# A selective scan over 16 units a pair: ten units' drives made on the matrix engine, in a new order

## The chip, the core and the metric

The kernel runs on one NeuronCore of a Trainium2 chip. The metric is the device time of one execution in microseconds (us); the median of three runs before the change is 3546.38 us (3542.87 to 3549.61).

The engines are called PE (matrix products, results into PSUM), DVE (vectors; the only one here that runs the recurrence), ACT (one-input functions), POOL (vectors, from SBUF only) and SP (issues the DMAs). Each works through its own list of instructions in order; semaphores tie the lists together.

## What is computed

The program is a small audio network: a tokenizer, a Mamba block, a mixture of experts, attention and a second mixture. The change touches only the scan of the Mamba block, which is in the reference:

```python
def step(h, inp):
    dt_t, B_t, C_t, u_t = inp
    dA = jnp.exp(dt_t[..., None] * A)
    h = dA * h + (dt_t * u_t)[..., None] * B_t[:, None, :]
    y = jnp.einsum('bds,bs->bd', h, C_t)
    return (h, y)
...
_, ys = jax.lax.scan(step, h0, (T(dt), T(Bm), T(Cm), T(u)))
y = jnp.swapaxes(ys, 0, 1) + D_param * u
y = y * _silu(z)
return jnp.einsum('ble,de->bld', y, out_proj_w)
```

There are 64 sequences of 248 steps, 256 channels and 16 states of each channel.

## The kernel before

`scan` (L785) takes the sequences two by two: 32 **pairs** of 2 x 248 = 496 columns. A pair's work is cut into 16 **units**, one for each **place** p = 0 to 15 of the order in which all engines take them. A unit is two states times 64 channels on the 128 partitions, and two **quarters** j of the channels beside each other (2 x 496 columns); the two units with the same two states and the other channels form a **couple** (L808). Couples share the rows of B and C of their two states, `bc[o]` (L827).

For a unit the work is:

- **decay**, exp(dt A): ACT, two instructions (`feed`, L1074). Units at even places write the PSUM banks `decay_ps`, those at odd places the SBUF tiles `decay_sb`; there is one set of each, so a unit waits for the scans of the unit two places before (L1080).
- **drive**, (dt u) B: made in one of three ways. At the odd places (`PE_DRIVES`, L800) PE multiplies the transposed dt u by diagonal matrices of B, `diag`, into the one buffer `drive_ps` (`make_drive`, L1019, 32 matmul records a unit), quarter by quarter after the scans that read the buffer before (L1027). ACT lays these diagonals ahead, eight a couple, two a step (`lay`, L1092; `lay_two`, L1101), from columns of B that a DMA brings number by number into `bT` (`load_columns`, L891). At places 6 and 14 POOL multiplies (L1228). At the other six DVE does (L1169), from rows of B that ACT copies to PSUM once a couple (`keep_b`, L1066).
- **scan**: DVE, one instruction a quarter (L1197).
- **part**, h times C: POOL, one instruction (`weigh`, L1238). `state` and `part` have DEPTH = 4 buffers, so the scan at place p waits for the part of p - 4 (L1191), and the part for the sum of p - 4 (L1244).
- **sum** over the states: PE, four matmul records into `y_ps` (`add_up`, L981).

Once a pair: POOL makes dt u of the next pair after its part of place 4 (`step_times_input`, L1223, L1253), as soon as the loads of `inner` and `steps` have landed; PE transposes it (L1007); DVE multiplies the finished sum by the gate after its place 2 (L1214); ACT starts the next sum (L1106); PE projects the gated sum (L990).

SP's list (`pair`, L932, and the refills, L952) goes in order too. After each couple's last part it asks for that couple's rows for the next pair; the last of these (L922) waits for the part of place 15. Right behind it, with no wait that is still open by then, stand the eight DMAs of the B columns (L944), then `inner` and `steps` (L945, L883), then the rest. PE's list is written out in L1036 to L1051: the drives are made LAG = 5 places ahead, each ahead of the sum at its place.

Of the kernel before, what the change touches and what calls it, by code (L numbers as in the profile page):

```python
# [11 lines left out]
P = 128  # L12
# [456 lines left out]
PAIR = 2 * L  # L469
# [315 lines left out]
def scan(nc, io, spill, rates, mixed, ident):  # L785
# [11 lines left out]
    EARLY = 3  # L797
    ORDER = [m // 2 + (m % 2) * (STATES // 4) for m in range(STATES // 2)]
    POOL_DRIVES = (6, 14)
    PE_DRIVES = tuple(range(1, PLACES, 2))  # L800
    DVE_DRIVES = [p for p in range(PLACES) if p not in POOL_DRIVES + PE_DRIVES]
    NDVE, NPOOL, NPE = len(DVE_DRIVES), len(POOL_DRIVES), len(PE_DRIVES)
    COUPLES = NPE // 2
    LAYS = 2 * BLOCKS
    LAG = 5
    FIRST_PE = STATES // 2

    def couple(p):  # L808

        return (p // 4) * 2 + p % 2  # L810

    def half_of(p):

        return p % 4 // 2

    with Scope(nc, "scan") as sc:
# [9 lines left out]

        bc = [sc.sb(f"bc{o}", [P, 2, PAIR]) for o in range(len(ORDER))]  # L827
        drive = [sc.sb(f"drive{r}", [P, 2, PAIR]) for r in range(2)]
# [6 lines left out]
        decay = [bank[:, 0:PAIR].rearrange("p (b t) -> p b t", b=2) for bank in decay_ps]  # L835
        decay_sb = [sc.sb(f"decay_sb{j}", [P, PAIR]) for j in quarters]
        kept_decay = [tile[:, :].rearrange("p (b t) -> p b t", b=2) for tile in decay_sb]
        y_ps = sc.ctx.enter_context(nc.psum_tensor("scan.y_ps", [P, KH, 512], F32))
# [9 lines left out]
            [sc.sem(f"{n}{s}") for s in slots] for n in ("ins_in", "gates_in", "twice_dt_in", "twice_dtu_in", "bT_in", "out_sent"))  # L848
        bc_in = [sc.sem(f"bc_in{o}") for o in range(len(ORDER))]
        dtu_ready, b_kept, decay_ready, driven, pool_driven, scanned, parted, summed = (  # L850
# [14 lines left out]
        with nc.Block() as block:  # L865
            @block.sync
            def _(sp):
# [39 lines left out]
                def load_rates(t, s, o):  # L907

                    for i in range(2):
                        n = 2 * ORDER[o] + i  # L910
                        if o % 2:
                            sp.dma_start(bc[o][lanes[i], 1, :],
                                         rates[bass.ds(number(t, s), 1), n, 1, :].broadcast_to([D, PAIR])
                                         ).then_inc(bc_in[o], 16)
                        else:
                            sp.dma_start(bc[o][lanes[i], :, :].rearrange("p x c -> p (x c)"),
                                         rates[bass.ds(number(t, s), 1), n:n + 1].rearrange("a n x c -> (a n) (x c)")
                                         .broadcast_to([D, 2 * PAIR])).then_inc(bc_in[o], 16)

                def refill(t, s, o):  # L920

                    sp.wait_ge(parted, counted(t, s, o // 2 * 4 + 2 + o % 2) + 1)  # L922

                    sp.sem_inc(asked, 1)
                    load_rates(*job_after(t, s), o)
# [6 lines left out]
                def pair(t, s):  # L932
# [18 lines left out]
                    if not final:  # L951
                        for o in range(len(ORDER)):  # L952
                            if o == 2:
                                spread_dtu(*job_after(t, s))
                                if not is_job(t, s, 0):
                                    store(*job_before(t, s))
                            refill(t, s, o)
                    else:
                        store(*job_before(t, s))

                load(0, 0)
                load_columns(0, 0)
                for o in range(len(ORDER)):
                    load_rates(0, 0, o)
                    if o == 1:
                        spread_dtu(0, 0)
# [10 lines left out]
            def _(pe):  # L977
# [3 lines left out]
                def add_up(t, s, p):  # L981

                    pe.wait_ge(parted, counted(t, s, p) + 1)
                    pe.sem_inc(seen, 1)
                    for j in quarters:
                        last = pe.matmul(y_ps[lanes[j], half_of(p), 0:PAIR], fold[:, :], part[p % DEPTH][:, j, :],  # L986
                                         start=False, stop=(p in (PLACES - 3, PLACES - 1)), skip_group_check=True)
                    last.then_inc(summed, 1)
# [30 lines left out]
                def make_drive(t, s, p):  # L1019

                    x = PE_DRIVES.index(p)
                    w, k = x // 2, x % 2
                    pe.wait_ge(laid, (number(t, s) * COUPLES + w + 1) * LAYS)
                    if x == 0:
                        pe.wait_ge(turned_kept, (number(t, s) + 1) * KH)
                    for j in quarters:
                        pe.wait_ge(scanned, scans(counted(t, s, p) - 2, j))  # L1027
                        pe.sem_inc(seen, 1)
# [7 lines left out]
                def pair(t, s):  # L1036
                    final = is_job(t, s, PAIRS - 1)
                    if not is_job(t, s, 0):
                        project(*job_before(t, s))
                    make_drive(t, s, LAG)  # L1040
                    pe.wait_ge(y_ready, (number(t, s) + 1) * KH)
                    for p in range(PLACES):
                        if p and p + LAG in PE_DRIVES:
                            make_drive(t, s, p + LAG)
                        if p == PLACES - 3 and not final:
                            make_drive(*job_after(t, s), 1)
                        add_up(t, s, p)
                        if p in (5, 8) and not final:
                            turn(*job_after(t, s), p // 8)
# [10 lines left out]
            def _(act):  # L1060
# [5 lines left out]
                def keep_b(t, s, m):  # L1066

                    act.wait_ge(bc_in[2 * m], (number(t, s) + 1) * 32)
                    before = sum(p < 4 * m for p in DVE_DRIVES)
                    if m or not is_job(t, s, 0):  # L1070
                        act.wait_ge(driven, number(t, s) * NDVE + before)
                    act.activation(b_ps[:, 0:PAIR], bc[2 * m][:, 0, :], ACT.Copy).then_inc(b_kept, 1)

                def feed(t, s, p):  # L1074

                    n = 2 * ORDER[couple(p)]
                    for j in quarters:
                        dt = twice_dt[s][:, half_of(p), j, :].rearrange("p (b t) -> p b t", b=2)
                        q = 2 * half_of(p) + j
                        act.wait_ge(scanned, scans(counted(t, s, p) - 2, j))  # L1080
                        act.activation((kept_decay if p in PE_DRIVES else decay)[j][:, :, 1:L], dt[:, :, 1:L], ACT.Exp,  # L1081
                                       scale=a_neg[:, q, n:n + 1]).then_inc(decay_ready, 1)
# [38 lines left out]
                def pair(t, s):  # L1121
                    first, final = is_job(t, s, 0), is_job(t, s, PAIRS - 1)
                    act.wait_ge(twice_dt_in[s], t * 64 + 64)
                    for p in range(PLACES):
                        feed(t, s, p)
                        if p < LAG and first:
                            for step in range(LAG - 1 + 2 * p, LAG + 1 + 2 * p if p < LAG - 1 else PLACES):
                                lay_two(t, s, step)
                        elif p < LAG:
                            lay_two(t, s, p - LAG + PLACES)  # L1130
                        elif not final:
                            lay_two(*job_after(t, s), p - LAG)
                        if p % 4 == 2 and p < PLACES - 2:
                            keep_b(t, s, p // 4 + 1)
                        if p == PLACES - 2 and not final:
# [10 lines left out]
                start_sum(0, 0)  # L1146
                for step in range(LAG - 1):
                    lay_two(0, 0, step)
# [4 lines left out]
            def _(dve):  # L1153
                for j in quarters:
                    dve.memset(decay[j][:, :, 0:1], 0.0).then_inc(zeroed, 1)
                    dve.memset(kept_decay[j][:, :, 0:1], 0.0).then_inc(zeroed, 1)
                dve.wait_ge(zeroed, 4)

# [10 lines left out]
                def make_drive(t, s, p):  # L1169

                    if p not in DVE_DRIVES:
                        return
                    dve.wait_ge(b_kept, number(t, s) * (len(ORDER) // 2) + p // 4 + 1)
                    dve.wait_ge(twice_dtu_in[s], t * 64 + 64)
                    dve.tensor_tensor(drive[p // 2 % 2][:, :, :], over_tiles(b_ps[:, 0:PAIR], 2),  # L1175
                                      twice_dtu[s][:, half_of(p), :, :], ALU.mult).then_inc(driven, 1)

                def run(t, s, p):
# [7 lines left out]
                    else:  # L1186
                        dve.wait_ge(driven, number(t, s) * NDVE + DVE_DRIVES.index(p) + 1)
                        source = drive[p // 2 % 2]
                    if p >= DEPTH or not is_job(t, s, 0):

                        dve.wait_ge(parted, count - DEPTH + 1)  # L1191
                    for j in quarters:
                        dve.wait_ge(decay_ready, count * 2 + j + 1)
                        if p in PE_DRIVES:
                            dve.wait_ge(pe_driven, (number(t, s) * NPE + PE_DRIVES.index(p)) * 2 + j + 1)
                        factor = decay_sb[j] if p in PE_DRIVES else decay_ps[j]
                        dve.tensor_tensor_scan(state[p % DEPTH][:, j, :], factor[:, 0:PAIR], source[:, j, 0:PAIR], 0.0,  # L1197
# [1566 lines left out]
```

## Time and profile before

| | |
|---|---|
| median of three runs | 3546.38 us (3542.87 to 3549.61) |
| profiled execution | 3546.25 us, span 3543.7 us, mean clock of PE 0.934 of full speed |
| busy over the span | PE 84%, DVE 71%, POOL 58%, ACT 59% |
| the scan | from 527 to 1928 us; 32 pairs of about 42.8 us |

The page of a profile gives busy time by engine, the span in 40 slices, the DMA queues, the chain that ended last and the costliest groups of instructions. The timeline lists the instructions of one engine in order of time, neighbours of one kind merged (x3 is three of them), with the idle time before them and what ended it. A stretch's row gives the busy time of each engine in it. Instructions on DVE, ACT and POOL overlap their neighbours by about 0.1 us, so a duration is read best from one start to the next.

### The profile page before, as it was taken

What the parts mean: (1) busy time and instruction counts of PE and PEld (TensorE: products, weight loads), DVE (VectorE), ACT (ScalarE), POOL (GpSimd) and SP (SyncE); (2) the same over time, 40 slices, a digit from 0 to 9 for tenths busy, and PEclk for the clock granted to TensorE, in tenths of its full rate; (3) what the DMA queues carried; (4) which work ended last, traced back from release to release, by engine and by line L of the source; (5) the groups of instructions that cost most, each with busy time, mean ns of one, the idle gap of its engine ahead of it and who ended that gap; (6) DMA issues with size and microseconds to landing.
All of it is one profiled execution on the core that took longest, in us unless ns stands there. A gap on an engine that the chain in (4) does not pass through costs nothing. (4 is left out here: it accounts for less than half of the span.)

```text
span 3543.7 us, 87507 instructions
## 1 busy us (share of the span) xinstructions
PE 2968.0 (84%) x26826; PEld 1908.4 (54%) x26826; DVE 2504.9 (71%) x3668; ACT 2079.9 (59%) x4428; POOL 2053.7 (58%) x1279
## 2 busy tenths in 40 slices
PE   8968956778787777878775976999798985999999
PEld 4546644445444444544443764666576863555555
DVE  2447758999999999999996874444453355555665
ACT  2237867788788887888884753444343453343443
POOL 2228877999999999999997531222110121222222
PEclk9979978999999999999998967999898976999999
DMA  2225548666666666666662420101101123333332
GB/s 87 76 82 207 212 176 182 162 154 153 160 153 153 160 153 156 164 160 163 160 159 64 129 72 20 25 25 26 29 24 31 44 62 70 75 74 74 74 74 51
DMA packets 353388, 378.86 MB, mean 107 GB/s; under 512 B 192907, under 2 KB 310029, under 8 KB 349197
## 3 DMA queue, kind: packets, MB, share of 16 engines
q1 hardware_dynamic: 353292, 377.67, 41.7%
q8 instruction: 51, 0.84, 0.1%
q14 instruction: 45, 0.36, 0.0%
HBM read 261.21 MB, written 79.74 MB: 96 GB/s over the span
## 5 line engine op out<-in xcount | busy, mean ns | idle before, releaser
L1245 POOL TENSOR_TENSOR scan.part<-scan.state,scan.bc 128x992 f32<-128x992 f32 x512 | 1156.5, 2289 | 20.1 <-DVE scan.state L1197 19.5
L1031 PE MATMUL scan.drive_ps<-scan.diag,scan.dtuT 124*64 124x124 f32 x8192 | 541.3, 277 | 162.3 <-DVE scan.state L1197 143.7
L1031 PEld LDWEIGHTS scan.drive_ps<-scan.diag,scan.dtuT 124*64 124x64 f32 x8192 | 461.5, 139 | 344.8 <-issue 344.4
L986 PE MATMUL scan.y_ps<-scan.part,scan.fold 128*64 128x496 f32 x2048 | 517.7, 594 | 115.7 <-POOL scan.part L1245 115.3
L1197 DVE TENSOR_TENSOR_SCAN scan.state<-scan.decay_sb,scan.drive_ps 128x496 f32<-128x496 f32 x512 | 575.2, 1163 | 0.3 <-issue 0.3
L1081 ACT ACTIVATE scan.decay_sb<-scan.twice_dt,scan.a_neg 128x494 f32<-128x494 f32 x512 | 353.9, 704 | 168.7 <-DVE scan.state L1197 168.5
L1197 DVE TENSOR_TENSOR_SCAN scan.state<-scan.decay_ps,scan.drive 128x496 f32<-128x496 f32 x384 | 430.4, 1160 | 0.3 <-ACT scan.decay_ps L1081 0.3
L2688 POOL TENSOR_TENSOR moe2.accT<-moe2.accT,moe2.wy 128x256 f32<-128x256 f32 x217 | 157.5, 726 | 441.4 <-DVE moe2.wy L2655 441.4
L2612 ACT ACTIVATE moe2.hid<-moe2.hid_ps,moe2.b 128x256 f32<-128x256 f32 x496 | 208.3, 471 | 340.6 <-PE moe2.hid_ps L2561 340.6
L1081 ACT ACTIVATE scan.decay_ps<-scan.twice_dt,scan.a_neg 128x494 f32<-128x494 f32 x512 | 336.2, 665 | 58.8 <-DVE scan.state L1197 58.5
L1098 ACT ACTIVATE scan.diag<-keep.ident,scan.bT 124x124 f32<-124x124 f32 x1024 | 343.8, 384 | 36.8 <-DMA scan.bT<-rates 36.2
L2644 DVE TENSOR_SCALAR moe2.hid<-moe2.hid_ps,moe2.b 128x256 f32<-128x256 f32 x496 | 217.1, 479 | 190.3 <-PE moe2.hid_ps L2561 190.3
L986 PEld LDWEIGHTS scan.y_ps<-scan.part,scan.fold 128*64 128x64 f32 x2048 | 140.1, 137 | 297.8 <-issue 297.4
L2561 PE MATMUL moe2.hid_ps<-moe2.now,moe2.w 64*128 64x256 f32 x1984 | 283.9, 405 | 6.2 <-ACT moe2.now L2625 6.2
L2572 PE MATMUL moe2.y_ps<-moe2.hid,moe2.w 128*64 128x256 f32 x1984 | 270.7, 394 | 6.6 <-DVE moe2.hid L2644 6.6
L1175 DVE TENSOR_TENSOR scan.drive<-scan.b_ps,scan.twice_dtu 128x992 f32<-128x992 f32 x192 | 223.8, 1166 | 19.7 <-DMA scan.twice_dtu<-scan.dtu 19.7
L2561 PEld LDWEIGHTS moe2.hid_ps<-moe2.now,moe2.w 64*128 64x128 f32 x1984 | 172.7, 188 | 105.3 <-issue 90.3
L1994 ACT ACTIVATE moe1.a_sb<-moe1.a_ps,moe1.b 128x256 f32<-128x256 f32 x248 | 104.1, 471 | 152.3 <-PE moe1.a_ps L1934 152.3
L2572 PEld LDWEIGHTS moe2.y_ps<-moe2.hid,moe2.w 128*64 128x64 f32 x1984 | 121.0, 136 | 125.8 <-issue 89.8
L1197 DVE TENSOR_TENSOR_SCAN scan.state<-scan.decay_ps,scan.pdrive 128x496 f32<-128x496 f32 x128 | 144.3, 1168 | 12.2 <-POOL scan.part L1245 12.1
L597 PE MATMUL min.xs_ps<-min.x,min.taps 64*128 64x248 f32 x1024 | 130.9, 410 | 21.0 <-DVE min.half_b L709 13.4
L1235 POOL TENSOR_TENSOR scan.pdrive<-scan.twice_dtu,scan.bc 128x992 f32<-128x992 f32 x64 | 146.6, 2291 | 0.0
(292 smaller groups left out, 5001.3 us busy)
## 6 DMA issues: line engine op xcount, KB each, us to landing
scan.bc<-rates SPq DMA_DIRECT2D x256, 248.0 KB
spill<-min.kept SPq DMA_DIRECT2D x32, 992.0 KB, 3.9
scan.twice_dt<-spill SPq DMA_DIRECT2D x128, 248.0 KB, 6.1
scan.bc<-rates SPq DMA_DIRECT2D x256, 124.0 KB
scan.twice_dtu<-scan.dtu SPq DMA_DIRECT2D x128, 248.0 KB, 7.1
moe2.gates<-spread SPq DMA_DIRECT2D x62, 512.0 KB, 6.2
spill<-min.steps SPq DMA_DIRECT2D x32, 496.0 KB, 2.6
scan.inner<-spill SPq DMA_DIRECT2D x32, 496.0 KB, 3.6
```

The costliest lines, as they stand in the source:

```text
L986: last = pe.matmul(y_ps[lanes[j], half_of(p), 0:PAIR], fold[:, :], part[p % DEPTH][:, j, :], start=False, stop=(p in (PLACES - 3, PLACES - ...
L1031: last = pe.matmul(drive_ps[lanes[i], j, q * HALF:(q + 1) * HALF], dtuT[s][0:HALF, k, q, lanes[j]], diag[w][0:HALF, i, q, :], start=True, ...
L1081: act.activation((kept_decay if p in PE_DRIVES else decay)[j][:, :, 1:L], dt[:, :, 1:L], ACT.Exp, scale=a_neg[:, q, n:n + 1]).then_inc(dec ...
L1098: act.activation(diag[w][0:HALF, i, q, :], ident[0:HALF, 0:HALF], ACT.Copy, scale=bT[s][0:HALF, q, 2 * w + i:2 * w + i + 1]).then_inc(laid, 1)
L1175: dve.tensor_tensor(drive[p // 2 % 2][:, :, :], over_tiles(b_ps[:, 0:PAIR], 2), twice_dtu[s][:, half_of(p), :, :], ALU.mult).then_inc(driv ...
L1197: dve.tensor_tensor_scan(state[p % DEPTH][:, j, :], factor[:, 0:PAIR], source[:, j, 0:PAIR], 0.0, ALU.mult, ALU.add).then_inc(scanned, 1)
L1245: pool.tensor_tensor(part[p % DEPTH][:, :, :], state[p % DEPTH][:, :, :], over_tiles(bc[o][:, 1, :], 2), ALU.mult).then_inc(parted, 1)
L2561: last = pe.matmul(hid_ps[e % 2][a][:, k * COLS:(k + 1) * COLS], w1[rows[a], at:at + P], now[s][rows[a], :], start=True, stop=True, skip_g ...
L2572: last = pe.matmul(y_ps[e % 2][a * D:(a + 1) * D, 0:COLS], w2[:, e, k, :], hid[e % 2][k][:, a, :], start=(k == 0), stop=(k == KE - 1))
L2612: last = act.activation(hid[e % 2][k][:, 0, :], hid_ps[e % 2][0][:, k * COLS:(k + 1) * COLS], ACT.Relu, bias=b1[:, e, k:k + 1])
L2644: last = dve.tensor_scalar(hid[e % 2][k][:, 1, :], hid_ps[e % 2][1][:, k * COLS:(k + 1) * COLS], b1[:, e, k:k + 1], 0.0, ALU.add, ALU.max)
L2688: pool.tensor_tensor(accT[s][:, :], accT[s][:, :], wy[(s + e) % 2][:, :], ALU.add).then_inc(added, 1)
```

## The change

Ten units' drives are made on PE, one on POOL (place 13) and five on DVE (places 0, 2, 4, 7, 10). The places of the couples are written out in a table; PE's are now 1, 3, 5, 6, 8, 9, 11, 12, 14 and 15. The SBUF decays have two sets, used in turn by PE's units; the PSUM decays, one set still, serve the six others. Five couples' diagonals are laid in place of four: 40 instructions a pair, from place 5 of the pair before on. PE's states are now the last ten (FIRST_PE = 6), so `bT` has ten columns; the code of `load_columns` and `lay` is as it was. B rows are loaded and copied for three couples in place of four. SP asks for the couples in the order of their last places.

```diff
-    ORDER = [m // 2 + (m % 2) * (STATES // 4) for m in range(STATES // 2)]
-    POOL_DRIVES = (6, 14)
-    PE_DRIVES = tuple(range(1, PLACES, 2))
-    DVE_DRIVES = [p for p in range(PLACES) if p not in POOL_DRIVES + PE_DRIVES]
+    AT = ((0, 2), (1, 3), (4, 7), (5, 6), (8, 9), (10, 13), (11, 12), (14, 15))
+    PE_COUPLES = (1, 3, 4, 6, 7)
+    B_COUPLES = (0, 2, 5)
+    FIRST_PE = 2 * len(B_COUPLES)
+    POOL_DRIVES = (13,)
+    PE_DRIVES = tuple(p for o in PE_COUPLES for p in AT[o])
+    OTHERS = [p for p in range(PLACES) if p not in PE_DRIVES]
+    DVE_DRIVES = [p for p in OTHERS if p not in POOL_DRIVES]
...
-    LAG = 5
-    FIRST_PE = STATES // 2
+    LAID_FROM = 5
+    STEPS = COUPLES * LAYS // 2
+    DRIVEN_AT = {0: 5, 2: 6, 3: 8, 5: 9, 6: 11, 8: 12, 9: 14, 11: 15}
+    KEEP_B = {2: 1, 8: 2}
...
+    def lay_place(step):
+
+        return LAID_FROM + step * PLACES // STEPS
...
-        decay_sb = [sc.sb(f"decay_sb{j}", [P, PAIR]) for j in quarters]
+        decay_sb = [[sc.sb(f"decay_sb{r}{j}", [P, PAIR]) for j in quarters] for r in range(2)]
...
-                        n = 2 * ORDER[o] + i
-                        if o % 2:
+                        n = first_state(o) + i
+                        if o in PE_COUPLES:
...
-                    sp.wait_ge(parted, counted(t, s, o // 2 * 4 + 2 + o % 2) + 1)
+                    sp.wait_ge(parted, counted(t, s, AT[o][1]) + 1)
...
-                        for o in range(len(ORDER)):
-                            if o == 2:
+                        for at, o in enumerate(sorted(range(len(AT)), key=lambda o: AT[o][1])):
+                            if at == 2:
...
+                    before = PE_DRIVES[x - 1] - (PLACES if x == 0 else 0)
...
-                        pe.wait_ge(scanned, scans(counted(t, s, p) - 2, j))
+                        pe.wait_ge(scanned, scans(counted(t, s, before), j))
...
-                    make_drive(t, s, LAG)
+                    make_drive(t, s, DRIVEN_AT[0])
...
-                        if p and p + LAG in PE_DRIVES:
-                            make_drive(t, s, p + LAG)
+                        if p and p in DRIVEN_AT:
+                            make_drive(t, s, DRIVEN_AT[p])
...
+                    on_pe = p in PE_DRIVES
+                    alike = PE_DRIVES if on_pe else OTHERS
+                    x, apart = alike.index(p), 2 if on_pe else 1
+                    before = alike[x - apart] - (PLACES if x < apart else 0)
+                    out = kept_decay[x % 2] if on_pe else decay
...
-                        act.wait_ge(scanned, scans(counted(t, s, p) - 2, j))
+                        if before >= 0 or not is_job(t, s, 0):
+                            act.wait_ge(scanned, scans(counted(t, s, before), j))
...
-                        if p < LAG and first:
-                            for step in range(LAG - 1 + 2 * p, LAG + 1 + 2 * p if p < LAG - 1 else PLACES):
+                        if first and p < LAID_FROM:
+                            for step in range(4 + 3 * p, min(7 + 3 * p, STEPS) if p < LAID_FROM - 1 else STEPS):
                                 lay_two(t, s, step)
-                        elif p < LAG:
-                            lay_two(t, s, p - LAG + PLACES)
-                        elif not final:
-                            lay_two(*job_after(t, s), p - LAG)
+                        for step in range(STEPS):
+                            if lay_place(step) == p and not final:
+                                lay_two(*job_after(t, s), step)
+                            if lay_place(step) == p + PLACES and not first:
+                                lay_two(t, s, step)
```

## Rows read from the trace of the kernel before

**Rows 1.** The page: engines' busy time; DVE and POOL in 40 slices.

```profile
PE 2968.0 (84%) x26826; PEld 1908.4 (54%) x26826; DVE 2504.9 (71%) x3668; ACT 2079.9 (59%) x4428; POOL 2053.7 (58%) x1279
...
DVE  2447758999999999999996874444453355555665
...
POOL 2228877999999999999997531222110121222222
```

**Rows 2.** Stretches of one pair each: busy time, mean clock, DMA share.

```profile
1189.16:1231.91 42.75, 33.60 (x349) 20.48 (x347) 42.32 (x41) 34.42 (x73) 42.75 (x20) 1.00 0.67 158
1231.91:1274.70 42.79, 33.62 (x349) 20.47 (x346) 42.32 (x40) 34.53 (x73) 42.79 (x20) 1.00 0.66 158
```

**Rows 3.** Timeline of POOL: start us, us, instruction, count, idle before.

```profile
1201.47 6.78 POOL L1245 TENSOR_TENSOR scan.part<-scan.state,scan.bc 128x992 f32<-128x992 f32 x3
1208.22 2.28 POOL L1225 TENSOR_TENSOR scan.dtu<-scan.steps,scan.inner 128x992 f32<-128x992 f32 x1
...
1221.72 2.29 POOL L1235 TENSOR_TENSOR scan.pdrive<-scan.twice_dtu,scan.bc 128x992 f32<-128x992 f32 x1
1223.97 18.05 POOL L1245 TENSOR_TENSOR scan.part<-scan.state,scan.bc 128x992 f32<-128x992 f32 x8
...
1251.01 2.28 POOL L1225 TENSOR_TENSOR scan.dtu<-scan.steps,scan.inner 128x992 f32<-128x992 f32 x1
```

**Rows 4.** Timeline of DVE over the same pair.

```profile
1189.14 2.24 DVE L1197 TENSOR_TENSOR_SCAN scan.state<-scan.decay_ps,scan.drive 128x496 f32<-128x496 f32 x2
...
1214.05 2.25 DVE L1197 TENSOR_TENSOR_SCAN scan.state<-scan.decay_sb,scan.drive_ps 128x496 f32<-128x496 f32 x2
...
1226.46 2.27 DVE L1197 TENSOR_TENSOR_SCAN scan.state<-scan.decay_ps,scan.pdrive 128x496 f32<-128x496 f32 x2 [0.43 <-POOL scan.part L1245]
...
1231.91 2.24 DVE L1197 TENSOR_TENSOR_SCAN scan.state<-scan.decay_ps,scan.drive 128x496 f32<-128x496 f32 x2
```

**Rows 5.** Timeline of SP, which issues every DMA: the loads after a pair.

```profile
1195.08 1.16 SPq L912 DMA_DIRECT2D scan.bc<-rates  x2
1197.31 4.14 SPq L200 DMA_DIRECT2D scan.bT<-rates  x8
1201.63 0.35 SPq L877 DMA_DIRECT2D scan.inner<-spill  x1
1202.17 0.35 SPq L877 DMA_DIRECT2D scan.steps<-spill  x1
```

**Rows 6.** DMA issues from 1000 to 1800 us: count, KB, median us to landing.

```profile
scan.steps<-spill SPq DMA_DIRECT2D x18, 496.0 KB, 4.6
```

**Rows 7.** Timeline of PE in the same pair.

```profile
1215.37 2.15 PE L1031 MATMUL scan.drive_ps<-scan.diag,scan.dtuT 124*64 124x124 f32 x32 [0.83 <-DVE scan.state L1197]
1217.32 1.86 PE L986 MATMUL scan.y_ps<-scan.part,scan.fold 128*64 128x496 f32 x8
...
1231.76 1.89 PE L1031 MATMUL scan.drive_ps<-scan.diag,scan.dtuT 124*64 124x124 f32 x32
1233.46 1.03 PE L986 MATMUL scan.y_ps<-scan.part,scan.fold 128*64 128x496 f32 x4
```

**Rows 8.** Timeline of ACT, where the first diagonals of a pair are laid.

```profile
1203.50 0.69 ACT L1098 ACTIVATE scan.diag<-keep.ident,scan.bT 124x124 f32<-124x124 f32 x2 [1.60 <-DMA scan.bT<-rates]
1204.09 1.25 ACT L1081 ACTIVATE scan.decay_ps<-scan.twice_dt,scan.a_neg 128x494 f32<-128x494 f32 x2
1205.29 0.67 ACT L1098 ACTIVATE scan.diag<-keep.ident,scan.bT 124x124 f32<-124x124 f32 x2
```

**Rows 9.** DMA, 1198.2 to 1203 us: bandwidth in 40 slices, packets.

```profile
GB/s 0 3 3 2 1 2 5 5 5 5 5 4 3 4 4 3 4 4 4 3 3 4 4 3 3 4 4 4 4 3 4 4 4 3 3 3 4 104 168 165
DMA packets 4094, 0.07 MB, mean 14 GB/s; under 512 B 4081, under 2 KB 4081, under 8 KB 4094
```

**Rows 10.** DMA, 534.5 to 537 us, the scan's start: packets.

```profile
DMA packets 1309, 0.01 MB, mean 2 GB/s; under 512 B 1309, under 2 KB 1309, under 8 KB 1309
```

**Rows 11.** DMA from 1203 to 1207 us: busy tenths in 40 slices.

```profile
DMA  1926246569599699799599699999489978999969
```

More of the change, by code:

```diff
@@ L797, in scan, with first_state @@
     EARLY = 3
-    ORDER = [m // 2 + (m % 2) * (STATES // 4) for m in range(STATES // 2)]
-    POOL_DRIVES = (6, 14)
-    PE_DRIVES = tuple(range(1, PLACES, 2))
-    DVE_DRIVES = [p for p in range(PLACES) if p not in POOL_DRIVES + PE_DRIVES]
+    AT = ((0, 2), (1, 3), (4, 7), (5, 6), (8, 9), (10, 13), (11, 12), (14, 15))
[6 more added lines that the diff above has]
+    DVE_DRIVES = [p for p in OTHERS if p not in POOL_DRIVES]
     NDVE, NPOOL, NPE = len(DVE_DRIVES), len(POOL_DRIVES), len(PE_DRIVES)
-    COUPLES = NPE // 2
+    COUPLES, NB = len(PE_COUPLES), len(B_COUPLES)
     LAYS = 2 * BLOCKS
-    LAG = 5
-    FIRST_PE = STATES // 2
+    LAID_FROM = 5
+    STEPS = COUPLES * LAYS // 2
+    DRIVEN_AT = {0: 5, 2: 6, 3: 8, 5: 9, 6: 11, 8: 12, 9: 14, 11: 15}
+    KEEP_B = {2: 1, 8: 2}
     def couple(p):
-        return (p // 4) * 2 + p % 2
+        return next(o for o, places in enumerate(AT) if p in places)
     def half_of(p):
-        return p % 4 // 2
+        return AT[couple(p)].index(p)
+    def first_state(o):
+        return 2 * B_COUPLES.index(o) if o in B_COUPLES else FIRST_PE + 2 * PE_COUPLES.index(o)
+    def lay_place(step):
+        return LAID_FROM + step * PLACES // STEPS
     with Scope(nc, "scan") as sc:
@@ L825, in scan @@
         twice_dt, twice_dtu = ([sc.sb(f"{n}{s}", [P, KH, 2, PAIR]) for s in slots] for n in ("twice_dt", "twice_dtu"))
-        bc = [sc.sb(f"bc{o}", [P, 2, PAIR]) for o in range(len(ORDER))]
+        bc = [sc.sb(f"bc{o}", [P, 2, PAIR]) for o in range(len(AT))]
         drive = [sc.sb(f"drive{r}", [P, 2, PAIR]) for r in range(2)]
@@ L835, in scan @@
         decay = [bank[:, 0:PAIR].rearrange("p (b t) -> p b t", b=2) for bank in decay_ps]
-        decay_sb = [sc.sb(f"decay_sb{j}", [P, PAIR]) for j in quarters]
-        kept_decay = [tile[:, :].rearrange("p (b t) -> p b t", b=2) for tile in decay_sb]
+        decay_sb = [[sc.sb(f"decay_sb{r}{j}", [P, PAIR]) for j in quarters] for r in range(2)]
+        kept_decay = [[tile[:, :].rearrange("p (b t) -> p b t", b=2) for tile in pair] for pair in decay_sb]
         y_ps = sc.ctx.enter_context(nc.psum_tensor("scan.y_ps", [P, KH, 512], F32))
@@ L848, in scan @@
             [sc.sem(f"{n}{s}") for s in slots] for n in ("ins_in", "gates_in", "twice_dt_in", "twice_dtu_in", "bT_in", "out_sent"))
-        bc_in = [sc.sem(f"bc_in{o}") for o in range(len(ORDER))]
+        bc_in = [sc.sem(f"bc_in{o}") for o in range(len(AT))]
         dtu_ready, b_kept, decay_ready, driven, pool_driven, scanned, parted, summed = (
@@ L962, in _ @@
                 load_columns(0, 0)
-                for o in range(len(ORDER)):
+                for o in range(len(AT)):
                     load_rates(0, 0, o)
@@ L986, in add_up @@
                         last = pe.matmul(y_ps[lanes[j], half_of(p), 0:PAIR], fold[:, :], part[p % DEPTH][:, j, :],
-                                         start=False, stop=(p in (PLACES - 3, PLACES - 1)), skip_group_check=True)
+                                         start=False, stop=(p >= PLACES - 2), skip_group_check=True)
                     last.then_inc(summed, 1)
@@ L1066, in keep_b @@
                 def keep_b(t, s, m):
-                    act.wait_ge(bc_in[2 * m], (number(t, s) + 1) * 32)
-                    before = sum(p < 4 * m for p in DVE_DRIVES)
+                    o = B_COUPLES[m]
+                    act.wait_ge(bc_in[o], (number(t, s) + 1) * 32)
+                    before = sum(p < AT[o][0] for p in DVE_DRIVES)
                     if m or not is_job(t, s, 0):
                         act.wait_ge(driven, number(t, s) * NDVE + before)
-                    act.activation(b_ps[:, 0:PAIR], bc[2 * m][:, 0, :], ACT.Copy).then_inc(b_kept, 1)
+                    act.activation(b_ps[:, 0:PAIR], bc[o][:, 0, :], ACT.Copy).then_inc(b_kept, 1)
                 def feed(t, s, p):
-                    n = 2 * ORDER[couple(p)]
+                    n = first_state(couple(p))
+                    on_pe = p in PE_DRIVES
[3 more added lines that the diff above has]
+                    out = kept_decay[x % 2] if on_pe else decay
                     for j in quarters:
@@ L1079, in feed @@
                         q = 2 * half_of(p) + j
-                        act.wait_ge(scanned, scans(counted(t, s, p) - 2, j))
-                        act.activation((kept_decay if p in PE_DRIVES else decay)[j][:, :, 1:L], dt[:, :, 1:L], ACT.Exp,
+                        if before >= 0 or not is_job(t, s, 0):
+                            act.wait_ge(scanned, scans(counted(t, s, before), j))
+                        act.activation(out[j][:, :, 1:L], dt[:, :, 1:L], ACT.Exp,
                                        scale=a_neg[:, q, n:n + 1]).then_inc(decay_ready, 1)
@@ L1125, in pair @@
                         feed(t, s, p)
-                        if p < LAG and first:
-                            for step in range(LAG - 1 + 2 * p, LAG + 1 + 2 * p if p < LAG - 1 else PLACES):
+                        if first and p < LAID_FROM:
+                            for step in range(4 + 3 * p, min(7 + 3 * p, STEPS) if p < LAID_FROM - 1 else STEPS):
                                 lay_two(t, s, step)
-                        elif p < LAG:
-                            lay_two(t, s, p - LAG + PLACES)
-                        elif not final:
-                            lay_two(*job_after(t, s), p - LAG)
-                        if p % 4 == 2 and p < PLACES - 2:
-                            keep_b(t, s, p // 4 + 1)
+                        for step in range(STEPS):
[3 more added lines that the diff above has]
+                                lay_two(t, s, step)
+                        if p in KEEP_B:
+                            keep_b(t, s, KEEP_B[p])
                         if p == PLACES - 2 and not final:
@@ L1146, in _ @@
                 start_sum(0, 0)
-                for step in range(LAG - 1):
+                for step in range(4):
                     lay_two(0, 0, step)
@@ L1155, in _ @@
                     dve.memset(decay[j][:, :, 0:1], 0.0).then_inc(zeroed, 1)
-                    dve.memset(kept_decay[j][:, :, 0:1], 0.0).then_inc(zeroed, 1)
-                dve.wait_ge(zeroed, 4)
+                    for r in range(2):
+                        dve.memset(kept_decay[r][j][:, :, 0:1], 0.0).then_inc(zeroed, 1)
+                dve.wait_ge(zeroed, 6)
                 dve.sem_inc(scanned, 4)
@@ L1172, in make_drive @@
                         return
-                    dve.wait_ge(b_kept, number(t, s) * (len(ORDER) // 2) + p // 4 + 1)
+                    dve.wait_ge(b_kept, number(t, s) * NB + B_COUPLES.index(couple(p)) + 1)
                     dve.wait_ge(twice_dtu_in[s], t * 64 + 64)
-                    dve.tensor_tensor(drive[p // 2 % 2][:, :, :], over_tiles(b_ps[:, 0:PAIR], 2),
+                    dve.tensor_tensor(drive[DVE_DRIVES.index(p) % 2][:, :, :], over_tiles(b_ps[:, 0:PAIR], 2),
                                       twice_dtu[s][:, half_of(p), :, :], ALU.mult).then_inc(driven, 1)
@@ L1187, in run @@
                         dve.wait_ge(driven, number(t, s) * NDVE + DVE_DRIVES.index(p) + 1)
-                        source = drive[p // 2 % 2]
+                        source = drive[DVE_DRIVES.index(p) % 2]
                     if p >= DEPTH or not is_job(t, s, 0):
@@ L1195, in run @@
                             dve.wait_ge(pe_driven, (number(t, s) * NPE + PE_DRIVES.index(p)) * 2 + j + 1)
-                        factor = decay_sb[j] if p in PE_DRIVES else decay_ps[j]
+                        factor = decay_sb[PE_DRIVES.index(p) % 2][j] if p in PE_DRIVES else decay_ps[j]
                         dve.tensor_tensor_scan(state[p % DEPTH][:, j, :], factor[:, 0:PAIR], source[:, j, 0:PAIR], 0.0,
```

## The prediction

> **What bounds the kernel now.** I read the page first: in slices 8 to 21 DVE and POOL are both at nine tenths or more [rows 1], so the stage that is changed is bound by one of the two, and the later stages, which the change leaves alone, are not. Next come the stretches of one pair: POOL is busy for the whole 42.75 or 42.79 us of it, DVE for 42.32, ACT for 34.4 and PE for 33.6 at full clock [rows 2]. POOL's timeline then shows no idle time before any instruction, and one `dtu` comes 42.79 us after the other [rows 3]: 19 instructions a pair (16 parts, two drives, one `dtu`) at 2.252 us each. DVE has one gap a pair, 0.43 us ahead of place 14, and POOL's part ends it [rows 4]: with four `state` buffers the scan at place 14 waits for the part of place 10, the first of the eight that start at 1223.97 [rows 3]. So POOL sets the period of 42.77 us, and DVE, at 39 instructions or 42.32 us, stands 0.45 us behind.
>
> A third chain is close. The part of place 15 ends about 1194.7 (six POOL instructions before the `dtu` at 1208.22) [rows 3]; SP wakes, issues the last refill at 1195.08, the eight column DMAs at 1197.31, `inner` at 1201.63, `steps` at 1202.17 [rows 5]; `steps` lands 4.6 us after its issue [rows 6], at 1206.8. That is 12.1 us after the part. The `dtu` needs it and starts at 1208.22, because POOL is busy until then: 1.4 us to spare. From there to the end of the next part 15 POOL has 13 instructions (`dtu`, eleven parts, one drive), 29.28 us. The loop from part to loads to `dtu` to part is thus 12.1 + 29.28 = 41.4 us, hidden now by 1.4.
>
> **POOL.** One drive of two goes: 18 x 2.252 = 40.5 us a pair, 2.25 less. The drive that stays (place 13) comes before the part of place 9, still between `dtu` and part 15, so the 13 instructions of the loop stay 13.
>
> **DVE.** One drive of six goes: 42.32 - 1.08 = 41.24 us. A new wait: PE's units are now neighbours four times (5-6, 8-9, 11-12, 14-15), and `drive_ps` is one buffer, so PE can make the second unit's quarter only after the first unit's scan of that quarter. A scan ends 1.16 us after its start (two take 2.24 to 2.27, and the next instruction starts after 2.17 [rows 4]); PE starts 0.15 later (the scan of 1214.05 ends at 1215.2, PE goes at 1215.37); a drive takes 1.95 us with a wait between its quarters and 1.70 without [rows 7], so a quarter with its drain is about 1.07. The quarter is there 1.16 + 0.15 + 1.07 = 2.4 to 2.5 us after the first scan's start, and DVE wants it at 2.17. At 5-6, 8-9 and 14-15 DVE makes a drive of its own between the two units (those of 7, 10 and the next 0), which gives 1.08 and covers this with 0.75 to spare. At 11-12 nothing stands between: 0.35 us a pair, bounded by 0 (were the drain hidden) and 1.1 (a whole quarter). DVE alone: 41.6 us.
>
> **PE.** Two drives more, 2 x 1.7 to 1.95: 33.6 becomes 37.0 to 37.5 of 41 to 42 us. Behind a waiting drive stand the sums, for which POOL waits four places on. I walked one pair with the starts above: the sum of place 0 comes after drive 5, about 14 us into the pair, and the part of place 4 wants it at 15 to 17; all others have 2 us or more. Nothing is charged.
>
> **ACT.** Eight diagonals more, two in 0.59 us, and a copy less: 34.4 + 2.4 - 0.5 = 36.3 us. The tight place is the wait for the columns: the first diagonals start at 1203.50, 14.4 us into the pair, after 1.60 idle [rows 8]. Then four are laid in place of two, 1.2 us, before the decay of place 6 (0.65 a quarter), whose scan DVE starts at 17.3 (16.25 now; the gate and two drives precede it, and the unit is PE's). With the columns 1.1 later (below) the decay ends at 17.3: even. Up to 0.3 us in a pair, inside the 0.45 that DVE has left below.
>
> **The loads.** `bT` gets ten columns in place of eight, 496 x 10 = 4960 numbers in place of 3968, each sent alone: the stream shows 4081 packets under 512 B, at 3 to 5 GB/s from about 1198.3 to 1202.7, then the first large packets of `inner` [rows 9]. That is 3968 in 4.4 us, 900 a us, with no pause between the DMAs though SP issues them over 4.1 us. At this rate 992 more take 1.1 us. `inner` and `steps` queue behind on the same engines, so they land later by up to 1.1. Bounds: below 0, if SP's issue time, which the number of columns does not change, sets the pace of the stream; above 1.9 us, at the rate of the scan's start, 1309 packets in 2.5 us [rows 10]. I take 0.7: the stream sets the end, but in the first microsecond after it the DMA engines are now half idle [rows 11], and with requests queued longer some of that comes back. The rest is smaller: six full and ten half `bc` transfers in place of eight and eight.
>
> [...] By bytes alone the growth would be 4 KB a pair and cost nothing, and the time that of the second case below.
>
> **The sum.** The period is the largest of POOL 40.5, DVE 41.6, and the loop 41.4 + 0.7 = 42.1. In 31 pairs (the first has no pair before it) 42.77 - 42.1 = 0.67 to 0.72 us each, 21 to 22 us. The start loses about 1.5: the first columns are longer by 1.1, and the first pair lays eight diagonals more. The profiled execution took 3546.25 us, 0.13 below the median, so 3546.25 - 22 + 1.5, **3525 us**.
>
> **How else it could go.** First, **DVE sets the pace**: the loop's growth is 0.2 or less, and the period 41.6, down to 41.24 without the wait at 11-12. For it speaks that SP's eight issues take almost as long as the stream. Time: 3546.25 - 36 + 1.5 = 3511, at best 3500. [...]
>
> Second, **the loop eats the gain**: it grows by 1.1 to 1.6 us, as the stream's own rate would have it with a landing a little delayed now and then, and the period is 42.5 to 43.0. Time 3539 to 3553: no change that can be told.
>
> Third, **slower**: the columns go at the slow rate of the scan's start, the loop grows by 1.9 to 43.3, and POOL stands idle before every `dtu`. Time: 3546.25 + 0.5 x 31 + 2 = 3564. It decides from a growth of 1.4 us on, where the loop passes 42.77. Against it: that rate came just after SP had been held up for 4 us in one issue, which it is not inside a pair [rows 5].
>
> **Chances.** The forecast (period 41.7 to 42.5, 3514 to 3539) 0.5; DVE's pace 0.24; the gain eaten 0.14; slower 0.12. About 0.2%, 7 us, is what a measurement of this kernel can tell from no change; so faster 0.74, same 0.14, slower 0.12. The range 3506 to 3548 leaves out the best of the first case and most of the third.
>
> **What would show it.** In the changed kernel POOL should have a gap of about 1.5 us a pair, nearly all ahead of `dtu` and ended by the DMA of `steps`; the columns' stream should last 5.5 us; DVE should wait about 0.35 us a pair for PE at place 12, and for POOL's part at 13 or 14. If POOL's gap is elsewhere, ended by DVE's scans, and the period is near 41.6, the loads' step is wrong. If DVE waits for PE at more places, or for ACT's decays at place 6 by more than 0.3 us, the walk through PE or ACT is wrong, and the period can exceed 42.1 without the loads.

## The result, and the profile after

The changed kernel took 3587.34 us (median of 4 runs, 3584.29 to 3590.99), the kernel before 3547.56 on the same chips: a ratio of 1.0114, with a 95% interval of 1.0097 to 1.0132. It is slower by 40 us where 22 us less were forecast.

The page of the changed kernel has, as busy time and then as idle time before a group with what ended it:

```profile
PE 3105.3 (87%) x28874; PEld 2057.3 (57%) x28874; DVE 2484.2 (69%) x3638; ACT 2108.3 (59%) x4652; POOL 1985.8 (55%) x1247
...
L1269 POOL TENSOR_TENSOR scan.part<-scan.state,scan.bc 128x992 f32<-128x992 f32 x512 | 1158.8, 2307 | 109.3 <-PE scan.y_ps L1000 84.0
L1221 DVE TENSOR_TENSOR_SCAN scan.state<-scan.decay_sb,scan.drive_ps 128x496 f32<-128x496 f32 x640 | 724.1, 1169 | 72.9 <-PE scan.drive_ps L1046 68.8
...
L1016 PE MATMUL scan.aux_ps<-scan.half_out,scan.gated 128*124 128x64 f32 x512 | 84.7, 337 | 60.5 <-issue 57.0
```

POOL and DVE are less busy than before, as they should be [rows 1]. But POOL's parts, which hardly ever waited, have 109 us of idle time before them, most of it ended by PE's sums; DVE's scans wait 69 us for PE's drives; and PE, which should not be the bound, waits 57 us at line 1016 (the first matmuls of a pair's list) for nothing that the profile names.

The periods tell where. From the start of place 0 to the next, pairs take turns: about 42.2 us and about 46.4. Two stretches of one pair each, as in [rows 2]:

```profile
1254.21:1296.52 42.31, 38.34 (x417) 25.59 (x415) 41.33 (x39) 33.66 (x76) 40.93 (x19) 0.96 0.67 156
1296.52:1342.54 46.02, 38.55 (x409) 26.41 (x406) 41.76 (x39) 36.82 (x85) 40.41 (x19) 0.93 0.61 143
```

In the long one DVE and POOL do the same work, with 3.3 and 4.2 us more of idle time. PE's timeline at the start of that pair shows the gap, between the last drive of one turn of its loop and the projection that opens the next:

```profile
1302.93 1.89 PE L1046 MATMUL scan.drive_ps<-scan.diag,scan.dtuT 124*64 124x124 f32 x32
1309.02 3.54 PE L1016 MATMUL scan.aux_ps<-scan.half_out,scan.gated 128*124 128x64 f32 x16 [4.19 <-issue]
1312.49 3.13 PE L1046 MATMUL scan.drive_ps<-scan.diag,scan.dtuT 124*64 124x124 f32 x32
```

and the same place half a turn later, in the middle of the loop body, does not:

```profile
1349.17 1.89 PE L1046 MATMUL scan.drive_ps<-scan.diag,scan.dtuT 124*64 124x124 f32 x32
1351.43 1.92 PE L1016 MATMUL scan.aux_ps<-scan.half_out,scan.gated 128*124 128x64 f32 x16 [0.37 <-issue]
1353.67 2.14 PE L1046 MATMUL scan.drive_ps<-scan.diag,scan.dtuT 124*64 124x124 f32 x32 [0.32 <-DVE scan.state L1221]
```

4.19 us pass, and then the projection takes 3.54 us in place of 1.92 and the drive after it 3.13 in place of 2.14. The granted clock, third from the end in a stretch's row, goes with it: after the gap it is 0.50 of full speed, half a turn later 1.00.

```profile
1309.02:1312.56 3.54, 3.54 (x18) 3.42 (x20) 1.72 (x2) 0.01 (x1) 1.92 (x1) 0.50 0.59 20
1351.43:1353.35 1.92, 1.92 (x16) 1.78 (x16) 1.92 (x2) 1.92 (x5) 1.92 (x2) 1.00 0.44 11
```

DVE meets the delay at the drive of place 5:

```profile
1308.50 2.24 DVE L1221 TENSOR_TENSOR_SCAN scan.state<-scan.decay_ps,scan.drive 128x496 f32<-128x496 f32 x2
1314.46 2.40 DVE L1221 TENSOR_TENSOR_SCAN scan.state<-scan.decay_sb,scan.drive_ps 128x496 f32<-128x496 f32 x2 [3.72 <-PE scan.drive_ps L1046]
1316.77 1.17 DVE L1199 TENSOR_TENSOR scan.drive<-scan.b_ps,scan.twice_dtu 128x992 f32<-128x992 f32 x1
1318.18 2.27 DVE L1221 TENSOR_TENSOR_SCAN scan.state<-scan.decay_sb,scan.drive_ps 128x496 f32<-128x496 f32 x2 [0.24 <-PE scan.drive_ps L1046]
```

and POOL at the part of place 4, which needs the sum of place 0 out of the way:

```profile
1295.10 15.84 POOL L1269 TENSOR_TENSOR scan.part<-scan.state,scan.bc 128x992 f32<-128x992 f32 x7
1316.55 2.32 POOL L1269 TENSOR_TENSOR scan.part<-scan.state,scan.bc 128x992 f32<-128x992 f32 x1 [5.61 <-PE scan.y_ps L1000]
```

The trace also holds the branch that closes PE's loop, which no view counts as busy. Its durations in us, over the 15 turns (the last one falls through):

```
before  0.22 0.22 0.22 0.22 0.22 0.22 0.22 0.22 0.22 0.22 0.22 0.22 0.22 0.22 0.08
after   3.58 4.97 4.30 4.03 5.08 4.82 4.72 4.95 4.04 3.92 4.99 5.16 5.36 4.66 0.08
```

The branches of ACT, DVE, POOL and SP take 0.04 to 0.07 us in both kernels. Last, the DMA queues from 1000 to 1800 us, the middle of the scan (packets, MB, share of the engines). The changed kernel:

```profile
q1 hardware_dynamic: 149968, 116.99, 63.2%
q8 instruction: 81, 1.33, 0.7%
q14 instruction: 45, 0.37, 0.2%
```

and the kernel before, where this is the only queue:

```profile
q1 hardware_dynamic: 132025, 125.05, 65.5%
```

So the changed kernel fetches instructions all through the scan (81 blocks of 16 KB on queue 8), and the kernel before fetches none. A turn of PE's loop is two pairs. Counted in the trace, a turn before has 1376 weight loads and matmuls (344 of each a pair, 32 of each a drive) and 137 other instructions, some 1510 in all; after, 1632 and 151, some 1780. In 14 taken branches the 4.4 us that each lost come to 61 us, more than the whole difference.

### The profile page after: what moved, and what is told of

The parts are those of the page before. It is cut to its first block and busy times, and to the rows that moved or that the text cites. A ratio compares the mean times of both kernels' runs of the same rounds, so it can differ in the third digit from the quotient of the medians.

```text
span 3587.6 us, 92078 instructions
## 1 busy us (share of the span) xinstructions
PE 3105.3 (87%) x28874; PEld 2057.3 (57%) x28874; DVE 2484.2 (69%) x3638; ACT 2108.3 (59%) x4652; POOL 1985.8 (55%) x1247
## 5 line engine op out<-in xcount | busy, mean ns | idle before, releaser
L1221 DVE TENSOR_TENSOR_SCAN scan.state<-scan.decay_sb,scan.drive_ps 128x496 f32<-128x496 f32 x640 | 724.1, 1169 | 72.9 <-PE scan.drive_ps L1046 68.8
L1046 PEld LDWEIGHTS scan.drive_ps<-scan.diag,scan.dtuT 124*64 124x64 f32 x10240 | 590.6, 142 | 271.7 <-issue 265.8
L1046 PE MATMUL scan.drive_ps<-scan.diag,scan.dtuT 124*64 124x124 f32 x10240 | 679.8, 281 | 66.1 <-DVE scan.state L1221 49.4
L1120 ACT ACTIVATE scan.diag<-keep.ident,scan.bT 124x124 f32<-124x124 f32 x1280 | 421.4, 391 | 125.3 <-DMA scan.bT<-rates 119.7
L1103 ACT ACTIVATE scan.decay_sb<-scan.twice_dt,scan.a_neg 128x494 f32<-128x494 f32 x640 | 415.8, 699 | 6.2 <-DVE scan.state L1221 6.0
L1221 DVE TENSOR_TENSOR_SCAN scan.state<-scan.decay_ps,scan.drive 128x496 f32<-128x496 f32 x320 | 359.3, 1164 | 0.5 <-ACT scan.decay_ps L1103 0.3
L1103 ACT ACTIVATE scan.decay_ps<-scan.twice_dt,scan.a_neg 128x494 f32<-128x494 f32 x384 | 248.4, 670 | 92.6 <-DVE scan.state L1221 92.1
L1199 DVE TENSOR_TENSOR scan.drive<-scan.b_ps,scan.twice_dtu 128x992 f32<-128x992 f32 x160 | 187.1, 1170 | 20.8 <-DMA scan.twice_dtu<-scan.dtu 20.3
L329 PE MATMUL tok.feat_ps<-tok.xt,tok.w 128*64 128x496 f32 x576 | 137.0, 633 | 10.8 <-DMA tok.xt<-xT 10.8
L1016 PE MATMUL scan.aux_ps<-scan.half_out,scan.gated 128*124 128x64 f32 x512 | 84.7, 337 | 60.5 <-issue 57.0
```

The costliest lines, as they stand in the source:

```text
L1046: last = pe.matmul(drive_ps[lanes[i], j, q * HALF:(q + 1) * HALF], dtuT[s][0:HALF, k, q, lanes[j]], diag[w][0:HALF, i, q, :], start=True, ...
L1103: act.activation(out[j][:, :, 1:L], dt[:, :, 1:L], ACT.Exp, scale=a_neg[:, q, n:n + 1]).then_inc(decay_ready, 1)
L1120: act.activation(diag[w][0:HALF, i, q, :], ident[0:HALF, 0:HALF], ACT.Copy, scale=bT[s][0:HALF, q, 2 * w + i:2 * w + i + 1]).then_inc(laid, 1)
L1199: dve.tensor_tensor(drive[DVE_DRIVES.index(p) % 2][:, :, :], over_tiles(b_ps[:, 0:PAIR], 2), twice_dtu[s][:, half_of(p), :, :], ALU.mult). ...
```

## The experiments

Theory A is that the loop body no longer stays on chip from one turn to the next, so that each taken branch waits for instructions. Its rivals are B, the new order (neighbours on one buffer, drives ahead of the sums), and C, the longer columns, for which ACT waits at place 5, some 5 us in the long pairs and 3 in the short ones.

**PE's list written out, without a loop.**

```diff
-                all_jobs(pe, PAIRS, pair)
+                for n in range(PAIRS):
+                    pair(n // 2, n % 2)
```

> The changed kernel with PE's list of the scan written out for all 32 pairs, so that PE has no loop there; everything else as in the changed kernel. Theory A, the loop-closing branch: PE's branch takes 3.6 to 5.4 us in the 14 turns of the changed kernel and 0.22 in the kernel before, and PE then runs on at a lower clock; without the branch every second pair falls from 46.4 to about 42.2 us, 14 or 15 times 4.2 is 59 to 63 us, and the time is 3525 to 3530. Theory B, the new order (PE's neighbours share one buffer, drives stand ahead of the sums): the order stays, so 3587. Theory C, the longer columns hold up ACT at place 5 in every second pair: they stay, so 3575 to 3587.

Measured: 3619.08 us, 1.0193 of the kernel before (1.0173 to 1.0213): slower still, which none of the three expected. The waits from 1000 to 1800 us (us in all, times, longest) say why it decides nothing between them:

```profile
PE scan.drive_ps L1046 <- issue: 54.1, 65, 5.3
...
DVE scan.state L1222 <- PE scan.drive_ps L1046: 43.4, 23, 4.4
```

The list written out has no branch, but blocks come on queue 8 all along: 60 of 16 KB from 1000 to 1800 us, in which the trace has 15318 instructions of PE. That is 255 a block, put as 256 below, an estimate from this count. PE stood waiting for no named reason 65 times in front of drives, up to 5.3 us at a time (several of them 0.2 to 0.5 us). In one wait, from 1035.7 to 1040.9 us, the next block began to move at 1038.3. Why it came so late stays open.

**A hint on the loop's back edge.**

```diff
-def all_jobs(eng, count, job):
+def all_jobs(eng, count, job, **how):
...
-    with eng.Fori(0, inner) as i:
+    with eng.bass.Fori(0, inner, engines=OrderedEngineSet([eng.engine]), **how) as i:
...
-                all_jobs(pe, PAIRS, pair)
+                all_jobs(pe, PAIRS, pair, hint_back_edge=True)
```

> [...] Theory A: the branch falls to well under 1 us, and the time to 3525 to 3535. [...] Theories B and C: 3587.

Measured: 3520.00 us, 0.9926 (0.9910 to 0.9943). The change is now 25 us faster than the kernel before, and 67 us faster than without the hint. The trace has one more instruction of PE a turn, BRANCH_PREFETCH_HINT, 0.3 us after the start of the branch. The branch takes 0.22 us (0.24 the first time), and the queue that carried 81 blocks carries none from 1000 to 1800 us. How the hint brings that about was not shown; shown is only that no block is fetched on that queue:

```profile
q1 hardware_dynamic: 154500, 124.93, 65.8%
q14 instruction: 49, 0.40, 0.2%
```

The packets of queue 14, of 8 KB, go on at the rate of the changed kernel while PE's branch takes 0.22 us, so they are not what the branch had waited for. Whose they are the views do not tell. The pairs no longer take turns:

```profile
1054.82:1096.21 41.39, 37.94 (x419) 25.47 (x417) 41.22 (x39) 34.48 (x79) 41.20 (x19) 0.96 0.66 158
1096.21:1137.61 41.40, 37.78 (x411) 25.01 (x409) 41.23 (x39) 35.95 (x84) 40.45 (x19) 0.96 0.67 157
```

**The loop begun at the first slot of an instruction block, and at slot 64.** Both start from the changed kernel, without the hint.

```diff
-                all_jobs(pe, PAIRS, pair)
+                all_jobs(pe, PAIRS, pair, head_slot={mybir.EngineType.PE: 0})
```

> The changed kernel with PE's loop placed so that its first instruction is the first of an instruction block. Theory A in the form that the body of some 1780 instructions (1632 matrix and weight instructions, 150 others) just fails to stay on chip because it begins in the middle of a block: the body then touches one block less, stays, the branch is 0.2 us and the time 3525 to 3530. If it is the length alone: 3587, as with theories B and C.

> The changed kernel with PE's loop begun at slot 64 of an instruction block in place of slot 0; the same body. Theory A1, blocks: a body of about 1780 instructions touches seven blocks of 256 from slot 0 on and eight from slot 64 on, and it is the eighth that no longer stays: the branch takes 4 to 5 us again, 3580 to 3590. Theory A2: any fixed place would do, since what helped at slot 0 was something else about the entry into the loop: 3515 to 3525.

Measured: 3516.83 us from slot 0, 0.9918 (0.9900 to 0.9936), and 3586.58 from slot 64, 1.0106 (1.0083 to 1.0130). The branch takes 0.21 to 0.22 us from slot 0 and 3.9 to 5.4 from slot 64. From slot 0 no block comes on queue 8 from 1000 to 1800 us; from slot 64 they are back:

```profile
q1 hardware_dynamic: 154338, 124.67, 65.7%
q14 instruction: 49, 0.40, 0.2%
...
q1 hardware_dynamic: 146446, 117.22, 62.0%
q8 instruction: 81, 1.33, 0.8%
```

The two kernels have the same instructions in the same order. By the 256 a block, 1780 instructions cover seven blocks from slot 0 and reach into an eighth from slot 64, so it is where the body lies as much as its length. B and C are out as causes of the slowdown: both slots keep the order and the columns.

The count of blocks says more. From one taken branch to the next the changed kernel fetches nine blocks (126 in its 14 turns, 8 to 10 in one), and so does the kernel from slot 64: the whole body comes anew in every turn, and one block beyond the eight that it covers from slot 64. In the changed kernel one block begins to move from 1.3 us before to 1.3 us after the start of each taken branch, and another 0.5 to 2.3 us after that one; the branch, of 3.6 to 5.4 us, ends later than both begin. From slot 0 the first turn fetched eight blocks, again one more than the body covers, and the later turns none. So what came in eight blocks was not fetched again, and where a turn took nine on average, they came in every turn. What the extra block holds was not shown. Nor was the reason that the hint works: 1780 instructions cover eight blocks from nearly every slot, and yet with the hint no turn from 1000 to 1800 us fetches one.

**The kernel before, with four pairs a turn of PE's loop.**

```diff
-                all_jobs(pe, PAIRS, pair)
+                pair(0, 0)
+                with pe.Fori(0, 7) as i:
+                    for n in range(1, 5):
+                        pair(2 * i + n // 2, n % 2)
+                for n in range(29, PAIRS):
+                    pair(n // 2, n % 2)
```

> The kernel before with PE's loop taken over four pairs a turn in place of two: the same instructions in the same order, a body of some 3020 in place of 1510, six taken branches in place of 14. Theory A: each taken branch now takes 4 to 5 us, the first sums of the pair behind it come late and POOL, which sets the pace, waits 3 to 4 us for them: 18 to 24 us more, 3565 to 3571. Theories B and C, which lay the loss on the new order and on the columns: 3547, no change.

Measured: 3568.74 us, 1.0060 (1.0043 to 1.0077), 23 us more. Six branches took 3.4 to 4.1 us each, and the gap stands at the same place of PE's list in a kernel that has none of the change:

```profile
1121.37 1.89 PE L1031 MATMUL scan.drive_ps<-scan.diag,scan.dtuT 124*64 124x124 f32 x32
1126.65 3.54 PE L1002 MATMUL scan.aux_ps<-scan.half_out,scan.gated 128*124 128x64 f32 x16 [3.39 <-issue]
1130.12 2.87 PE L1031 MATMUL scan.drive_ps<-scan.diag,scan.dtuT 124*64 124x124 f32 x32
```

**Sixteen columns in place of ten, with the hint.** This takes up the step on the loads: `bT` gets all 16 columns, of which ten are used.

```diff
-        bT = [sc.sb(f"bT{s}", [P, BLOCKS, STATES - FIRST_PE]) for s in slots]
+        bT = [sc.sb(f"bT{s}", [P, BLOCKS, STATES]) for s in slots]
...
-                                  rates[bass.ds(number(t, s), 1), FIRST_PE:, 0, q * HALF:(q + 1) * HALF]
+                                  rates[bass.ds(number(t, s), 1), :, 0, q * HALF:(q + 1) * HALF]
```

> The changed kernel with the hint, and all 16 columns of B loaded into bT in place of the ten that are used: 7936 numbers a pair in place of 4960, which is three times the growth that the change brought. If the stream's rate (900 numbers a us) sets when inner and steps land, they land 2 to 3.3 us later, the loop of part, loads and dtu goes from about 41.5 to 43.5 to 44.8 us, and the time from 3520 to 3580 to 3620. If SP's issue time sets it: 3520, no change.

Measured: 3557.15 us, 1.0026 (1.0016 to 1.0037), 37 us over the ten columns: between the two expectations. POOL's timeline of the kernel with the hint, two `dtu`:

```profile
1072.02 2.30 POOL L1250 TENSOR_TENSOR scan.dtu<-scan.steps,scan.inner 128x992 f32<-128x992 f32 x1
...
1113.65 2.29 POOL L1250 TENSOR_TENSOR scan.dtu<-scan.steps,scan.inner 128x992 f32<-128x992 f32 x1 [0.73 <-DMA scan.steps<-spill]
```

and with 16 columns:

```profile
1083.11 2.30 POOL L1250 TENSOR_TENSOR scan.dtu<-scan.steps,scan.inner 128x992 f32<-128x992 f32 x1 [3.13 <-DMA scan.steps<-spill]
...
1126.30 2.30 POOL L1250 TENSOR_TENSOR scan.dtu<-scan.steps,scan.inner 128x992 f32<-128x992 f32 x1 [2.58 <-DMA scan.steps<-spill]
```

POOL's wait for `steps` grows from 0.8 to 2.4 us a pair (means over pairs 6 to 28, as all that follow), and the period from 41.6 to 43.1. From the end of part 15 to the landing of `steps` the traces give 12.0 us in the kernel before, 12.2 with ten columns and the hint, 13.7 with 16. The loop is real, and 992 numbers cost 0.2 to 0.5 us in it.

Neither expectation has the way it comes about. SP's eight column DMAs, with ten columns:

```profile
1062.53 4.32 SPq L201 DMA_DIRECT2D scan.bT<-rates  x8
1067.03 0.35 SPq L892 DMA_DIRECT2D scan.inner<-spill  x1
```

and with 16:

```profile
1115.03 5.21 SPq L201 DMA_DIRECT2D scan.bT<-rates  x8
1120.42 0.35 SPq L892 DMA_DIRECT2D scan.inner<-spill  x1
```

From the first of them to `inner` SP takes 4.3 us in the kernel before, 4.6 with ten columns and 5.7 with 16, so the issue time is not independent of the columns: of the 1.5 us by which 16 columns put the landing off, 1.2 are a later issue. The stream of single numbers lasts 4.6, 4.9 and 6.0 us, some 860, 1010 and 1320 a us, so 900 a us is not its limit. What slows the issues stays open: the changed kernel, with ten columns and no hint, takes 5.7 us to `inner` too.

**Loads first.** With the hint, `inner` and `steps` are requested ahead of the columns, and the diagonals start three places later.

```diff
-    LAID_FROM = 5
+    LAID_FROM = 8
...
-                            load_columns(*job_after(t, s))
-                            load(*job_after(t, s))
+                            load_both(*job_after(t, s))
+                            load_columns(*job_after(t, s))
+                            load_twice(*job_after(t, s))
```

> The changed kernel with the hint, inner and steps requested ahead of the columns, and the diagonals laid from place 8 on in place of 5, since the columns then land later. If the loads' loop still holds POOL at dtu (it waits 0.8 us for steps in most pairs with the hint), that wait goes, DVE alone sets the pace at 41.4 us a pair in place of 41.5, and the time falls by 3 to 4 us, from 3518 to 3514. If DVE set the pace already: 3518. If the later columns hold up ACT before place 8: slower, 3525 to 3560.

Measured: 3511.46 us, 0.9896 (0.9875 to 0.9918), the best of all, 34 us under the kernel before. POOL no longer waits at `dtu` (no idle time there in the pairs 6 to 28), and the mean period of the pairs 6 to 28 is 41.43 us, in place of 41.64. DVE's one wait for another engine is left:

```profile
DVE scan.state L1229 <- PE scan.drive_ps L1054: 3.3, 19, 0.2
```

## Why the prediction was wrong

**The step that failed is the one on PE**: "Two drives more, 2 x 1.7 to 1.95 ... Nothing is charged." It weighed the time of PE's new instructions and not their number. The list of a turn grew from some 1510 to some 1780, about nine blocks came in every turn where none had come before, and each of 14 turns lost 4.4 us at the branch, 61 us in all, and some more as PE ran behind it at a granted clock of 0.50. No rival had this either: the one on the slow side laid the loss on the columns and gave 3564.

What the runs show of the loop's size: a body of 1510 instructions covers at least six blocks, and its branch took 0.22 us with no block fetched. With 1780 the branch took 3.6 to 5.4 us in the changed kernel, 3.9 to 5.4 from slot 64 and 0.21 to 0.22 from slot 0. At how many instructions the fetches set in was not shown. The list written out gave 3619 us, and the loop with the hint 3520.

**The rest, with the branch taken out** (the run with the hint, 3520 us; the forecast was 3525):

- POOL, 40.5 us a pair, and DVE, 41.24 without waits: the two stretches above have 40.5 to 41.2 and 41.2 busy. Right.
- The wait between neighbours was forecast at 0.35 us a pair, at place 12. DVE waits there, once a pair, but for 0.18 us: 3.5 us in 20 times from 1000 to 1800 us. POOL's wait at `dtu` is there in 16 of 19 pairs, 0.8 us on average where 1.5 were forecast:

```profile
POOL scan.dtu L1250 <- DMA scan.steps<-spill: 15.7, 16, 1.8
...
DVE scan.state L1222 <- PE scan.drive_ps L1047: 3.5, 20, 0.2
```

- ACT at place 6: the scan starts 17.36 us into the pair on average, against 17.3 if nothing holds it up. Right that it was even.
- The loads: the term of 0.7 us was mis-sized. The landing came 0.2 us later, near the lower bound of 0 to 1.9. The step behind the term took 900 numbers a us for the stream's own rate, by which two columns more would lengthen it by 1.1 us; it grew by 0.3, and the landing went with SP's issues, which took 0.2 us longer.
- The period then is 41.64 us in place of 42.1. The loads' loop, 12.2 + 29.28 = 41.5, and DVE, 41.24 + 0.18 = 41.4, stand within 0.1 of each other, so the steady pair is near the first rival's 41.6 and not the forecast's 42.1. By this period alone the time would be 14 us under the forecast, and it is 5 under: the first three periods lost some 4 us against those of the kernel before where the sum had 1.5 for the start, and the four runs go from 3517 to 3523. That 3520 lies so near 3525 is in part luck.

In the changed kernel itself `steps` lands later than with the hint (13.8 us after part 15, against 12.2). Whether some of the loss beyond the branches goes there, and whether the instruction blocks that come meanwhile do it, was not tried.

## What to carry to other kernels

When a change lengthens the list of an engine inside a loop, count the instructions of a turn beside their time (here 1510 and 1780), and look in the DMA queues for instruction blocks during the loop: here none before and 81 after, from 1000 to 1800 us. Then look at the first instruction after the branch for idle time that nothing named has ended, here 4.19 us. If blocks come in every turn, try a hint on the closing branch or another place for its first instruction: here either gave back the loss (3520 and 3517 us, against 3587), and writing the loop out did not (3619).

## What the runs showed that was not expected

- The same 1780 instructions took 3517 us from slot 0 of a block and 3587 from slot 64: 70 us for a shift of 64 instructions.
- PE's list without a loop was the slowest of all, 3619 us, with waits of up to 5.3 us inside straight code.
- After a gap of 4.2 us PE's next 16 matmul records took 3.54 us in place of 1.92, at a granted clock of 0.50 in place of 1.00.
- With the hint, SP took 4.6 us from the first of the eight column DMAs to `inner` with ten columns and 5.7 with 16.
- The period took turns between 42.2 and 46.4 us: a turn of PE's loop is two pairs, and only every second pair crosses its edge.
